# Slots of the routing chain and the text normalization moved in a software-pipelined mixture-of-experts kernel

**Trace summary.** The page is one execution under the profiler, slowest core; times in us unless marked ns, Lnnn a source line. Parts: engine busy times, 40 slices in busy tenths (PEclk is TensorE's granted clock), DMA queues, the critical chain, the costliest instruction groups (busy, mean ns, idle before and its releaser), DMA issues. The chain is left out here.

```text
span 767.7 us, 12584 instructions
## 1 busy us (share of the span) xinstructions
PE 542.6 (71%) x3196; PEld 486.9 (63%) x3196; DVE 461.3 (60%) x1935; ACT 235.4 (31%) x644; POOL 452.4 (59%) x485
## 2 busy tenths in 40 slices
PE   3793357773797788778879888769978884989200
PEld 2692257763686677567868777658977773978100
DVE  4677587559455666736665767756654772567322
ACT  3511231302334333214442344224343331434000
POOL 6512266625477563535776576645677776777574
PEclk9996556656689776658898999888999897999755
DMA  7298100010956561258566686259888786999222
GB/s 147 54 303 226 25 24 24 23 46 11 301 172 197 162 183 36 79 184 264 172 191 184 199 260 205 89 158 314 265 275 284 215 257 193 354 350 328 88 79 62
DMA packets 91612, 133.95 MB, mean 174 GB/s; under 512 B 15538, under 2 KB 62890, under 8 KB 91542
## 3 DMA queue, kind: packets, MB, share of 16 engines
q1 hardware_dynamic: 79542, 110.41, 46.8%
q0 software_dynamic: 11520, 22.35, 9.5%
q10 hardware_dynamic: 480, 0.41, 0.4%
HBM read 97.02 MB, written 39.76 MB: 178 GB/s over the span
## 5 line engine op out<-in xcount | busy, mean ns | idle before, releaser
L1107 POOL DMA_INDIRECT xbuf<-x,pos x180 | 188.1, 1045 | 125.0 <-DVE pos L1429 68.8
L671 PE MATMUL gu<-space 128*128 128x256 f32 (+1 forms) x1032 | 233.0, 369 | 13.6 <-DVE space L1610 13.6
L1121 POOL DMA_INDIRECT gat<-ybuf,ypos x180 | 175.1, 973 | 62.0 <-issue 60.2
L1610 DVE SCALAR_TENSOR_TENSOR space<-gu,space 128x256 f32<-128x256 f32 (+1 forms) x258 | 106.9, 419 | 169.9 <-PE gu L671 84.2
L999 ACT ACTIVATE space<-gu,space 128x256 f32<-128x256 f32 (+1 forms) x258 | 109.4, 426 | 300.3 <-PE gu L671 295.0
L671 PEld LDWEIGHTS gu<-space 128*128 128x128 f32 x1032 | 178.8, 216 | 30.0 <-DVE space L1610 15.6
L671 PE MATMUL dn<-space 128*128 128x128 f32 x796 | 123.8, 298 | 21.4 <-DVE space L1610 21.2
L671 PEld LDWEIGHTS dn<-space 128*128 128x128 f32 x796 | 116.6, 212 | 30.9 <-DVE space L1610 26.4
L843 PE MATMUL xTp<-cst,space 128*128 128x128 f32 x199 | 49.2, 308 | 27.0 <-DMA space<-xbuf 19.3
L1055 POOL TENSOR_TENSOR rs<-ve,nhalf 128x4 f32<-128x4 f32 (+2 forms) x39 | 40.8, 1045 | 36.5 <-DVE ve L1344 35.8
L993 ACT COPY space<-xTp 128x256 f32<-128x256 f32 (+1 forms) x129 | 40.6, 315 | 29.5 <-PE xTp L843 29.5
(11 more groups left out here) (205 smaller groups left out, 700.5 us busy)
## 6 DMA issues: line engine op xcount, KB each, us to landing
space<-wall SPq DMA_DIRECT2D x129, 450.0 KB
space<-xbuf SPq DMA_DIRECT2D x70, 128.0 KB
ybuf<-space SPq DMA_DIRECT2D x70, 128.0 KB
xt<-in_txt_dram SPq DMA_DIRECT2D x16, 256.0 KB, 4.3
xbuf<-zero_rows SPq DMA_DIRECT2D x4, 1024.0 KB, 11.3
out_dram<-gat SPq DMA_DIRECT2D x16, 256.0 KB
space<-xbuf SPq DMA_DIRECT2D x59, 64.0 KB
ybuf<-space SPq DMA_DIRECT2D x59, 64.0 KB
```

The lines of the kernel that those rows point to most:

```text
L671: return nc.tensor.matmul(o, l, r, start=a, stop=z_)
L1107: nc.gpsimd.indirect_dma_start(out=xbuf, out_offset=bass.IndirectOffsetOnAxis(pos[0:p, c:c + 1], 0), in_=x2[n % NX2][0:p, m // 2 * D:(m // ...
L1121: nc.gpsimd.indirect_dma_start(out=gat[b][0:p, (k * W4 + j) * D:(k * W4 + j + 1) * D], out_offset=None, in_=ybuf[g], in_offset=bass.Indire ...
L1610: V.scalar_tensor_tensor(hid[q % 4][:, 0:cols(k)], gu_ps[q % 3][:, SLOT:SLOT + cols(k)], wts[k % NW][:, W_B + HT + t:W_B + HT + t + 1], si ...
```

**Old kernel.**

| what | value |
|---|---|
| time, median of 3 runs | 769.83 us (764.94 to 770.46) |
| profiled execution: time, span | 769.5 us, 767.7 us |
| busy PE / DVE / POOL / ACT | 542.6 / 461.3 / 452.4 / 235.4 us |
| mean granted TensorE clock | 0.8 of full speed |

**Task.**

```python
def reference(x, txt, gamma, beta, W, b, log_decay, mix_w, mix_b, Wg, Wgu, bgu, Wd, bd):
    h = tok(x, gamma, beta, W, b)             # 5 shifted copies, norm, 8x8 convolution, (16, 169, 128)
    h = concatenate([h, txt], axis=1)         # (16, 681, 128)
    h = h + attn(layernorm(h), ...)
    return h + ffn(layernorm(h), ...)

def attn(x, log_decay, mix_w, mix_b):
    decay = sigmoid(log_decay)
    p_s = decay[None, :] ** t[:, None]
    p_t = decay[None, :] ** (T - 1 - t)[:, None]
    return (p_t[None] * cumsum(p_s[None] * x, axis=1)) @ mix_w.T + mix_b

def ffn(x, Wg, Wgu, bgu, Wd, bd):             # 8 experts, 256 hidden, top 2
    topw, topi = top_k(x @ Wg, 2)
    topw = softmax(topw)
    comb = zeros((N, 8)).at[arange(N)[:, None], topi].add(topw)
    g, u = split(einsum("nd,edh->enh", x, Wgu) + bgu[:, None, :], 2, axis=-1)
    eo = einsum("enh,ehd->end", silu(g) * u, Wd) + bd[:, None, :]
    return einsum("end,ne->nd", eo, comb)
```

**Change tried.** Steps get other slots: routing, ranks, places, the scatters, the table and the mix (with the steps behind it) come earlier, `z_norm` of the text three slots later. Within one slot, `ranks` on PE now stands ahead of the tile matmuls, and `place` on DVE ahead of the tile products. No instruction is added or taken away.

```diff
--- before.py
+++ after.py
@@ -170,20 +170,20 @@
 SLOTS = 16
 FIRST = -4
 ITERS = 30
-AT = dict(text_load=(5, 8), text_stats=(4, 3), text_var=(4, 4), norm1=(4, 8), z_norm=(4, 14),
+AT = dict(text_load=(5, 8), text_stats=(4, 3), text_var=(4, 4), norm1=(4, 6), z_norm=(3, 1),
           z_T=(3, 11), text_decay=(3, 12), text_sums=(3, 13), text_y=(3, 14),
-          mix=(2, 5), mixed=(2, 6), mixed_stats=(2, 7), mixed_var=(2, 8), norm2=(2, 11), x_norm=(2, 14),
-          x_T=(1, 2), x_keep=(1, 3), logits=(1, 6), keep_logits=(1, 9), top_value=(1, 11), top_index=(1, 14),
-          gate_tanh=(0, 2), routing=(1, 15), rank=(0, 3), place=(0, 4), weights=(0, 5))
+          mix=(2, 4), mixed=(2, 5), mixed_stats=(2, 6), mixed_var=(2, 7), norm2=(2, 10), x_norm=(2, 13),
+          x_T=(1, 1), x_keep=(1, 3), logits=(1, 6), keep_logits=(1, 8), top_value=(1, 10), top_index=(1, 12),
+          routing=(1, 12), rank=(0, 1), place=(0, 3), gate_tanh=(0, 1), weights=(0, 4))
 TEXT_STEPS = ("text_load", "text_stats", "text_var", "norm1", "z_norm", "z_T", "text_decay", "text_sums", "text_y")
-SCATTER_SLOTS = (5, 6, 7, 8, 10, 11, 13, 14)
-TABLE_SLOT, PAD_SLOT, RESULT_SLOT = 5, 7, 10
+SCATTER_SLOTS = (4, 5, 7, 8, 9, 11, 12, 13)
+TABLE_SLOT, PAD_SLOT, RESULT_SLOT = 4, 7, 10
 
 
 
 
 SECOND = dict(stats_body=[(-2, 5, 0)], stats_rest=[(-2, 10, 0)], moments=[(-2, 11, 0)], norm=[(0, 5, 0)],
-              turn=[(0, 12, 4), (1, 12, 5), (3, 4, 6), (3, 7, 7)], gamma=[(0, 13, 4), (1, 13, 5), (3, 6, 6), (3, 9, 7)],
+              turn=[(0, 12, 4), (1, 12, 5), (3, 5, 6), (3, 7, 7)], gamma=[(0, 13, 4), (1, 13, 5), (3, 6, 6), (3, 9, 7)],
               conv=[(1, 14, 4), (2, 14, 5), (3, 8, 6), (3, 11, 7)], tokens=[(2, 1, 4), (3, 0, 5), (3, 11, 6), (3, 14, 7)],
               z_turn=[(2, 10, 4), (3, 10, 5), (3, 13, 6), (3, 15, 7)], decay=[(2, 11, 4), (3, 11, 5), (3, 14, 6), (4, 0, 7)],
               sums=[(4, 1, 0)], y=[(4, 1, 0)])
@@ -878,6 +878,8 @@
                         wait(pe, W.kept_ok, sum((n - AT["logits"][0], AT["logits"][1]) < (i, s) for n in range(CHUNKS)))
                         wait(pe, W.zs_ok, sum((n - AT["z_T"][0], AT["z_T"][1]) < (i, s) for n in TEXT_AT))
                         z_transposes(step)
+                    if due("rank", i, s):
+                        ranks(chunk_of("rank", i))
                     for k, t in units(i, s):
                         if t == 0 and first_of_group(k):
                             tile_T(k)
@@ -889,8 +891,6 @@
                                 down(k - 1)
                             if last_of_group(k):
                                 down(k)
-                    if due("rank", i, s):
-                        ranks(chunk_of("rank", i))
                     if due("x_T", i, s):
                         x_T(chunk_of("x_T", i))
                     if due("mix", i, s):
@@ -1656,6 +1656,8 @@
                         image_decay(step)
                     for _ in second("sums", i, s):
                         image_sums(1)
+                    if due("place", i, s):
+                        place(chunk_of("place", i))
                     for k, t in units(i, s):
                         hidden(k, t)
                         if t == 0 and k > 1 and not first_of_group(k) and not first_of_group(k - 1):
@@ -1663,8 +1665,6 @@
                         elif t == 1 and last_of_group(k):
                             row_keep(k - 1)
                             row_keep(k)
-                    if due("place", i, s):
-                        place(chunk_of("place", i))
                     if due("weights", i, s):
                         weights(chunk_of("weights", i))
                     for g in range(len(GROUPS)):
```

**Predicted.** While chunks are routed, waits between in-order engines bound the kernel, later POOL. Rank readout and mask waits gave about 25 us at most, counted as 12 us: 769.8 - 12 = about 758 us, range 742 to 773.

**Outcome.** New time over old: 0.9887, so faster.

| | median | lowest to highest | runs |
|---|---|---|---|
| before | 770.06 us | 759.11 to 775.3 us | 20 |
| changed | 759.39 us | 753.89 to 767.58 us | 20 |

The ratio changed to before is 0.9887, with a 95% interval of 0.9854 to 0.992: about 9 us faster (770 x 0.0113). A ratio and its interval leave out slow runs, those over 1.5% above the fastest of the same kernel, while the medians are of all runs, so a ratio can differ from the quotient of the two medians beside it. The profiled execution of the changed kernel took 756.8 us, with a span of 755.0 us and a mean granted clock of 0.80, as before; this pair of executions differs by 12.7 us, a little more than the ratio. PE's idle time fell from 225.1 (767.7 - 542.6) to 215.9 us (755.0 - 539.1), its busy time by 3.5 us.

A forecast was written before the change was run, and what follows sets the result against it.

The forecast's parts named there:

- The kind of limit: While chunks are routed no engine is full, waits between in-order engines set turn length; POOL limits 545 to 630 us.
- the main term of the sum: PE's wait for the rank readout from the bank the mix reuses: most of 15.9 us in 15 turns goes.
- The second term: The ranks' wait on PE for the mask: about half of 1.73 us saved in some 10 turns.
- POOL's wait for the places is slack: POOL's waits for the places, 68.8 us in 18 turns, were claimed to be mostly slack.
- The strongest way to a slower kernel: Ranks on PE wait for a late mask; with text delay, 793 us, half 781; chance 0.13 slower by over 1%.
- The other half of that fear: Text normalization moved back delays x_keep on ACT; shares the added 1 us in each of 23 turns.

**Why the forecast of the time held, and where its sum did not.**

**The main cause.** The change made the kernel 9 us faster (759.4 against 770.1 us, ratio 0.9887) because its routing chain stands earlier, above all the ranks (matmuls on PE that give each token its place within its expert), which now come ahead of the transposition of the normalized chunk on the same engine. With only the steps of the routing chain moved (top index, gate, routing, ranks, places, weights, scatters, table), the kernel took 750.2 us, ratio 0.983. The place of the ranks is needed: with everything moved, but the ranks one slot later than in the change and so again behind the transposition, it took 766.0 us, ratio 0.9976. It is not enough: with only the ranks moved ahead of the transposition in the old kernel, and their mask still made behind the text scan on DVE, it took 776.4 us, ratio 1.0125; PE then waited 24.2 us for masks, against 10.0 us before. That it is the earlier routing on DVE which the ranks need beside them is read from this wait; ranks and routing moved without the places, scatters and table were not run.

The Trainium skill, "PSUM — Partial Sum Buffer", section "Engine vs sequencer instructions", states that matmuls start in program order and that the queues of ScalarE, VectorE and GpSimd are strictly first in, first out. The trace agrees for PE: with the ranks ahead and the mask late, the transposition behind them started at 300.27, after PE's 3.90 us wait for the mask, though the chunk that it turns was normalized by 296.1 us.

**The kind of limit was read rightly.** The forecast was that no engine is full while chunks are routed, that the stretch in which POOL issues gathers beside scatters and the tail gain nothing, and that 12 us would come from the turns of the loop before them. Measured between equal marks of one execution of each kernel: 4.5 us from the start and the first turns, 7.1 us from turns 4 to 11, 4.0 us from turns 12 to 18, then 2.6 us lost in turns 19 to 22 and 0.3 us in the tail.

**The step that failed is the main term of the sum.** The forecast named the 15.9 us in which PE waits for DVE to read the ranks out of the PSUM bank that the mix (the matmul with the mixing weights) reuses, as the wait that mostly goes. It stayed, 16.0 us, and beside it the mix's wait for the count of tiles rose from 2.2 to 10.7 us. The second term, about half of the mask wait of one turn in some ten turns (8.7 us), failed too: there were four such waits, 10.0 us in all, and they rose to 12.4 us. What fell instead was the wait of the transposition for the normalized chunk, from 15.5 to 6.1 us, and that of the text's transposition, from 14.7 to 8.0 us. The forecast put no price on the mix's own earlier slot, which brings PE to the shared bank sooner; moved alone, it raised the readout wait from 15.9 to 26.9 us. Put back to its old slot in the changed kernel, the mix chain made the kernel faster still, 749.3 us, ratio 0.9706, and readout and count together fell from 26.7 to 11.3 us. For the routing chain alone the term was half right, as the readout wait fell from 15.9 to 7.0 us. So 758 us came close to 759.4 us in part by luck: the routing chain is worth more than the 12 us (13 us by its ratio, 20 us of the medians), and the mix chain, on which the sum put no price, took about 10 us of the medians back.

**How the mix chain takes it back is not shown.** That PE waits at the mix explains part at most: moved alone, the mix chain raised the waits for readout and count from 18.1 to 33.5 us and left the time at a ratio of 0.9998, while both transpositions waited less, 19.5 against 30.2 us. And PE is idle as long in the changed kernel as with the mix put back, 215.9 and 215.5 us; between these two executions it is the busy time of PE that differs, 539.1 us at a mean granted clock of 0.80 and 528.3 us at 0.82.

**That POOL's wait for the places is slack, as forecast, is not settled.** For it speaks that with the ranks behind the transposition this wait fell by 10.7 us, from 68.8 to 58.1 us, in one execution, and the ratio was 0.9976, with 1 inside its interval. Against it, this wait goes with the time over all eight kernels: 37.2 and 37.6 us in the two with the routing chain moved and the mix at its old slot (749.3 and 750.2 us), 52.8 us in the changed kernel, 64.4 and 68.3 us with the mix chain or the text alone moved (no gain), 68.8 us before, and 76.6 us with the ranks alone moved (776.4 us). It can be a cause or follow from the shorter turns; no run moved the places and scatters by themselves.

**The text normalization** moved back is no cause: alone it gave a ratio of 0.9996 (0.9948 to 1.0043). The strongest way to a slower kernel that the forecast named, ranks that wait in order for a late mask, is real, and the single moved number showed its price: 9.6 us (0.0125 x 770). In the change, with the routing moved too, the ranks' wait for masks is 12.4 us and not 24.2 us. The other half of that fear, text work delaying the chunk on ACT, did not show in that ratio of 0.9996.

**What stays open.** In turns 4 to 11 PE's idle time did not fall, 33.8 us before (146.7 - 112.9) and 35.9 us after (139.6 - 103.7); the stretch is shorter because the matmuls were, at a mean granted clock of 0.71 before and 0.76 after, a mean of the two levels of 1.2 and 2.4 GHz. With the routing chain alone moved it was 0.80, with 99.4 us of busy PE and 32.8 us idle. In turns 12 to 18 of the changed kernel it is the idle time that falls, from 32.4 to 26.2 us, at 0.86 and 0.85. In turns 19 to 22 the clock went from 0.92 to 0.88, with 4.5 us more busy PE, which is more than the 2.6 us lost there. The clock also differs between executions of one kernel: over 29 of the kernel before, the mean of the whole span lay between 0.787 and 0.820, and the spans of these two were 774.3 and 757.9 us. So single traces, above all the two at 0.82, can't tell an effect of the order on the clock from the spread of executions; the medians and ratios are over many. The Trainium skill, "TensorE: Matmul & The Clock Gate", section "What's actually happening", states that the engine is throttled by default and that its activity releases the throttle. Whether that ties the higher clock to the earlier steps, no run here shows. How much of the gain is waits and how much is clock, the runs don't separate. Nor do they tell the early scatters from the early ranks, or settle whether the text normalization adds to the routing chain: the two kernels with the routing chain but not the mix moved have medians of 750.2 and 749.3 us, but ratios of 0.983 and 0.9706.

**What to carry to other kernels.**

In a software pipeline of in-order engines, an instruction gains from standing earlier only if what it waits for is earlier too: move producer and consumer together, and look at what waits behind the consumer. For two steps that share a bank, look at the readout between them before bringing the second one forward: here that alone raised the wait for it from 15.9 to 26.9 us and gained nothing. When a bundle of moves gains a little, run its parts: here one part was worth 13 to 20 us and another took some 10 us back. And a wait that grows is not yet time lost: sum the idle time of the engine, and look at the clock, before it is called the cause.

**What was not expected.**

One number, the slot of the ranks, moved the time by 1.25% the wrong way in the old order, and nearly undid the change in the new one. And in the traced executions most of what the routing chain gave in turns 4 to 11 does not show as less idle time of PE but as shorter matmuls: busy 112.9 us at clock 0.71 before, 99.4 us at 0.80 with the routing chain alone moved, for the same number of instructions within 1% (580 and 576 in the trace). The second of these executions is the fastest of its kernel, so part of this can be the spread of executions.
